# Two graph convolutions as products with a matrix of edge counts, in a kernel of eight layers

## What was changed

The graph is turned into a 3,200 x 3,200 fp32 matrix in DRAM: entry (source, destination) is the number of edges between the two, plus one on the diagonal. Its 41 MB are cleared under the sort; after the sort each run of equal keys gets its length and its address; the diagonal is set by one transfer; and 416 indirect transfers, each with 128 elements of 4 bytes, write the counts (what is not the end of a run goes to a place behind the matrix). 40 of them are issued in the second attention layer, 376 at the start of the slices' stage. A convolution then multiplies the matrix, fetched in strips of 128 sources by 13 or 12 blocks of destinations, by the scaled projected rows, which stay in SBUF, and sums in PSUM over the 25 blocks of sources. The tables, the gathers and the one-hots of the two convolutions go. Lines that go with `gcn_table` are not repeated here.

```diff
+            nc.sync.wait_ge(zeroed.sem, zeroed.at(1))
+            for c in range(NB):
+                nc.sync.dma_start(k.pairs[128 * c:128 * (c + 1), :], e.zero[:, :]).then_inc(
+                    k.pairs_cleared.sem, k.pairs_cleared.up())
+        def pool():
+            nc.gpsimd.memset(e.zero[:, :], 0.0).then_inc(zeroed.sem, zeroed.up())
+        pool()
...
+            sp.wait_ge(stored[0].sem, stored[0].at(1))
+            keys0 = e.sorted[0].rearrange("a j -> (a j)").bitcast(I32)
+            own, above = (keys0[u:u + 53248].rearrange("(p c) -> p c", p=128) for u in (0, 416))
+            sp.dma_start(near[:, 1:417], own).then_inc(neighbours.sem, neighbours.up())
+            sp.dma_start(near[:, 417:418], above[:, 0:1],
+                         allow_slow_non_contiguous=True).then_inc(neighbours.sem, neighbours.up())
+            sp.dma_start(near[1:128, 0:1], own[0:127, 415:416],
+                         allow_slow_non_contiguous=True).then_inc(neighbours.sem, neighbours.up())
             for j, g in enumerate(graphs):
...
+        def pair_counts():
+            dump = float(PADDED * PADDED - 1)
+            step(k, vec.memset(near[0:1, 0:1], 0))
+            step(k, vec.tensor_scalar(carry[:, :], k.pidx[:, :], 416.0, 1.0, ALU.mult, ALU.add))
+            chain(k, vec.tensor_scalar, place[:, :], k.tiles[:, 0:416], carry[:, 0:1], None, ALU.add)
+            vec.wait_ge(neighbours.sem, neighbours.at(3))
+            chain(k, vec.tensor_scalar, pair[:, :], near[:, :], 3, 0xFFFFFF, ALU.arith_shift_right, ALU.bitwise_and)
+            step(k, vec.tensor_scalar(to[:, :], near[:, 1:417], 15, 4095, ALU.arith_shift_right, ALU.bitwise_and))
+            step(k, vec.tensor_scalar(of[:, :], near[:, 1:417], 3, 4095, ALU.arith_shift_right, ALU.bitwise_and))
+            chain(k, vec.tensor_copy, pairf[:, :], pair[:, :])
...
+            vec.tensor_scalar(ends[:, :], k.ident[:, :], start[:, 415:416], None,
+                              ALU.mult).then_inc(ended.sem, ended.up())
...
+            chain(k, vec.tensor_copy, k.pair_at[:, :], first[:, :])
+            step(k, vec.tensor_tensor(last[:, :], to[:, :], of[:, :], ALU.is_equal))
+            vec.wait_ge(joined.sem, joined.at(1))
+            chain(k, vec.tensor_tensor, ends[:, :], k.ps[7][:, 0:128], k.lmask[:, :], ALU.mult)
...
+            chain(k, vec.tensor_tensor, k.pair_count[:, :], start[:, :], last[:, :], ALU.add)
         def vector():
+            pair_counts()
             places(0, 0)
...
+            pe.wait_ge(ended.sem, ended.at(1))
+            mm(k, k.ps[7][:, 0:128], k.ones[:, :], ends[:, :]).then_inc(joined.sem, joined.up())
...
+def send_pairs(k, n):
+    gp, ring = k.nc.gpsimd, k.pair_ring
+    if k.pairs_sent == 0:
+        gp.wait_ge(k.pairs_cleared.sem, k.pairs_cleared.now())
+        gp.wait_ge(k.loops_put.sem, k.loops_put.now())
+    table = k.pairs_at_all.rearrange("(a b) -> a b", b=1)
+    for t in range(k.pairs_sent, k.pairs_sent + n):
+        if t >= len(ring.slots):
+            gp.wait_ge(ring.sem(t), ring.slots[t % len(ring.slots)].now())
+        send(k, table, k.pair_at[:, t:t + 1], k.pair_count[:, t:t + 1]).then_inc(ring.sem(t), ring.up(t))
+    k.pairs_sent += n
...
+    k.pairs_at_all = k.dram("pairs", (PADDED * PADDED + 53248,))
+    k.pairs = k.pairs_at_all[0:PADDED * PADDED].rearrange("(a b) -> a b", b=PADDED)
+    k.pairs_cleared = k.sem("pairs_cleared", 16, lasting=True)
+    k.loops_put = k.sem("loops_put", 16, lasting=True)
+    k.pair_ring, k.pairs_sent = k.ring("pairs_sent", 16), 0
...
+        k.nc.sync.wait_ge(k.pairs_cleared.sem, k.pairs_cleared.now())
+        loops = k.pairs_at_all[0:N * (PADDED + 1)].rearrange("(b p c) -> p b c", b=NB, c=PADDED + 1)
+        k.nc.sync.dma_start(loops[:, :, 0], k.ones[0:N // NB, 0:NB],
+                            allow_slow_non_contiguous=True).then_inc(k.loops_put.sem, k.loops_put.up())
...
         seg_softmax(k, L[:, :], H, 32 if H == 4 else 112, TS, k.m_flags, M[:, :])
+        if H == 1:
+            send_pairs(k, 40)
         seg_mean(k, T, table, k.dlA, L[:, :], acc[:, :], H, kept, M=M[:, :], own=own[:, :, :], x=x)
...
         sb = k.alloc(es)
         sw = sb("sw", [128, NB, 512])
+        send_pairs(k, 376)
...
+class PairChunks:
+    first = 13
+    width = 128 * first
+    R = 6
+    def __init__(self, k, es):
+        self.k = k
+        self.buf = k.alloc(es)("pairs", [128, self.R, self.width])
+        self.fetched = k.ring("pairs_fetched", self.R)
+        self.landed = []
+    def blocks(self, half):
+        return range(0, self.first) if half == 0 else range(self.first, NB)
+    def begin(self):
+        self.landed = []
+        for i in range(self.R):
+            self.fetch(i)
+    def fetch(self, i):
+        half, s = i // NB, i % NB
+        n = 128 * len(self.blocks(half))
+        self.k.nc.sync.dma_start(
+            self.buf[:, i % self.R, 0:n],
+            self.k.pairs[128 * s:128 * (s + 1), self.width * half:self.width * half + n]
+        ).then_inc(self.fetched.sem(i), self.fetched.up(i))
+        self.landed.append(self.fetched.slots[i % self.R].now())
+def pair_sums(k, chunks, xT, W, scale, h3, take, meanwhile=None):
     nc = k.nc
+    vec, act, pe, sp = nc.vector, nc.scalar, nc.tensor, nc.sync
+    R, first, blocks = chunks.R, chunks.first, chunks.blocks
     with ExitStack() as es:
         sb = k.alloc(es)
         k.begin()
         w = sb("w", [128, 2, D])
+        loaded, projected, scaled = k.sem("weights_loaded", 16), k.sem("projected"), k.sem("rows_scaled")
+        used = k.sem("pairs_used")
+        summed, taken = k.sem("block_summed"), k.sem("sums_taken")
+        def slot(b):
+            if b < first:
+                return b // 2, b % 2
+            j = b - first
+            return (7 if j < 2 else j // 2 - 1), j % 2
+        def sums(b):
+            bank, side = slot(b)
+            return k.ps[bank][:, D * side:D * side + D]
+        projection = k.ps[7][:, 0:D]
+        def ends_bank(b):
+            return slot(b)[1] == 1 or b == first - 1
         def sync():
             load_w(k, w, W, loaded)
+            for i in range(R, 2 * NB):
+                sp.wait_ge(used.sem, used.at(i - R + 1))
+                chunks.fetch(i)
+        def project(s):
+            for c in range(2):
+                ins = mm(k, projection, xT[:, c, 128 * s:128 * (s + 1)], w[:, c, :], start=(c == 0), stop=(c == 1))
+            ins.then_inc(projected.sem, projected.up())
         def tensor():
             pe.wait_ge(loaded.sem, loaded.at(2))
+            project(0)
+            for i in range(2 * NB):
+                half, s = i // NB, i % NB
+                if half == 0:
+                    pe.wait_ge(scaled.sem, scaled.at(s + 1))
+                    if s + 1 < NB:
+                        project(s + 1)
+                pe.wait_ge(chunks.fetched.sem(i), chunks.landed[i])
+                for b in blocks(half):
+                    bank, side = slot(b)
+                    if half == 1 and s == 0 and side == 0 and bank != 7:
+                        pe.wait_ge(taken.sem, taken.at(2 * bank + 2))
+                    at = 128 * (b - first * half)
+                    ins = mm(k, sums(b), chunks.buf[:, i % R, at:at + 128], h3[:, s, :], start=(s == 0 and side == 0),
+                             stop=(s == NB - 1))
+                    if s == NB - 1 and ends_bank(b) and b != blocks(half)[-1]:
+                        ins.then_inc(summed.sem, summed.up())
+                ins.then_inc(used.sem, used.up())
         def scalar():
+            for s in range(NB):
+                act.wait_ge(projected.sem, projected.at(s + 1))
+                act.mul(h3[:, s, :], projection, scale[:, s:s + 1]).then_inc(scaled.sem, scaled.up())
         def vector():
+            if meanwhile is not None:
+                meanwhile()
+            for half in range(2):
+                for j, b in enumerate(blocks(half)):
+                    if j // 2 < (len(blocks(half)) - 1) // 2:
+                        vec.wait_ge(summed.sem, summed.at(j // 2 + 1 + first // 2 * half))
+                    else:
+                        vec.wait_ge(used.sem, used.at(NB * (half + 1)))
+                    take(b, sums(b)).then_inc(taken.sem, taken.up())
         sync()
         tensor()
         scalar()
...
-def unit_turned(k, h3, dinv, brow, scale, xT):
+def unit_turned(k, h3, dinv, scale, xT):
...
         xT = sb("xT", [128, 2, 3200])
         dinv = sb("dinv", [128, NB])
         scale = sb("scale", [128, NB])
-        xn = sb("xn", [128, NB * D])
-        brow = sb("brow", [128, D])
-        normed_rows(k, x, xn[:, :], xT)
+        rows = sb("rows", [128, NB * D])
+        rows3 = rows[:, :].rearrange("p (b c) -> p b c", b=NB)
+        brow = [sb("brow", [128, D]) for _ in range(2)]
+        bias_loaded = k.sem("biases_loaded", 16, lasting=True)
+        for i in range(2):
+            load_row(k, brow[i], a[f'L2_gnn_b{i + 1}'], bias_loaded)
```

(120 more changed lines are left out.)

## What the kernel has to compute

```python
loops = jnp.arange(n, dtype=edge_index.dtype)
src = jnp.concatenate([edge_index[0], loops])
dst = jnp.concatenate([edge_index[1], loops])
deg = jax.ops.segment_sum(jnp.ones(src.shape[0], x.dtype), dst, num_segments=n)
dinv = jnp.where(deg > 0, jax.lax.rsqrt(jnp.maximum(deg, 1e-12)), 0.0)
norm = dinv[src] * dinv[dst]

def gcn_conv(h, W, b):
    m = (h @ W)[src] * norm[:, None]
    return jax.ops.segment_sum(m, dst, num_segments=n) + b
x1 = gcn_conv(x, W1, b1)
x1 = x1 / jnp.maximum(jnp.linalg.norm(x1, axis=-1, keepdims=True), 1e-12)
x2 = gcn_conv(x1, W2, b2)
return x2 + x
```

## Where the time went without the edit

| | us |
|---|---|
| median of 3 runs (lowest, highest) | 8006.71 (8005.63, 8016.4) |
| profiled execution | 8003.42 |
| its span | 8002.2 |
| PE busy | 4994.0 (62%) |
| DVE busy | 4606.6 (58%) |
| POOL busy | 4028.6 (50%) |
| ACT busy | 1509.2 (19%) |

### Its profile

One profiled execution on the slowest core, in us unless ns is written; L12 is line 12 of the kernel. 1 busy time (PEld: TensorE's weight loads), 2 busy tenths in 40 slices (PEclk: granted clock), 3 DMA queues, 4 the chain that ended last, 5 costly groups with the idle time before them and its releaser, 6 DMA issues. The chain is left out here.

```text
span 8002.2 us, 74996 instructions
## 1 busy us (share of the span) xinstructions
PE 4994.0 (62%) x20555; PEld 3492.4 (44%) x20556; DVE 4606.6 (58%) x9620; ACT 1509.2 (19%) x4641; POOL 4028.6 (50%) x4046
## 2 busy tenths in 40 slices
PE   0277756677667775557773155556657599463895
PEld 0265534555444444444442144344434244243564
DVE  9877789777896334441116844444453666796322
ACT  1022266222104100001111100000011222362110
POOL 0177720677200037747777677667754477472112
PEclk8588989888897887768885588866655555697898
DMA  0067744477550233323332233333332344465002
GB/s 30 22 199 233 230 143 152 140 233 235 182 174 10 70 118 103 103 82 106 104 97 23 75 105 103 92 97 103 103 73 65 86 137 137 104 181 159 28 31 66
DMA packets 515356, 906.57 MB, mean 113 GB/s; under 512 B 119425, under 2 KB 335963, under 8 KB 514707
## 3 DMA queue, kind: packets, MB, share of 16 engines
q0 software_dynamic: 174384, 410.38, 19.2%
q1 hardware_dynamic: 340579, 491.39, 18.7%
HBM read 671.37 MB, written 229.46 MB: 113 GB/s over the span
## 5 line engine op out<-in xcount | busy, mean ns | idle before, releaser
L167 PE MATMUL ps<-g,oh 128*128 128x256 f32 (+3 forms) x5280 | 1636.4, 471 | 1069.2 <-issue 700.5
L167 PEld LDWEIGHTS ps<-g,oh 128*128 128x128 f32 x5280 | 1217.3, 239 | 1487.9 <-issue 1008.7
L1280 DVE TENSOR_TENSOR h<-h,ps 128x256 f32 x1320 | 556.2, 421 | 960.1 <-PE ps L167 799.9
L171 POOL DMA_INDIRECT g<-gcn,src_m x880 | 868.4, 987 | 370.2 <-issue 267.4
L171 POOL DMA_INDIRECT g<-xl_g,src_m x880 | 853.4, 970 | 303.0 <-issue 246.4
L171 POOL DMA_INDIRECT g<-hx_rel,xtyp x440 | 428.5, 974 | 972.8 <-ACTq L125 839.1
L171 POOL DMA_INDIRECT attr<-attr_rows,ids x440 | 509.8, 1159 | 592.3 <-SPq L127 372.3
L167 PE MATMUL ps<-g,ident 128*128 128x256 f32 x1760 | 508.9, 440 | 300.7 <-DMA g<-xl_g,src_m 300.4
L171 POOL DMA_INDIRECT wide<-gat_rows,src_n x536 | 507.2, 946 | 248.7 <-issue 162.7
L167 PE MATMUL ps<-w,hT 128*128 (+2 forms) x1808 | 518.1, 435 | 170.4 <-ACT hT L2658 170.3
L1547 DVE TENSOR_SCALAR ohT<-rowb,pidx 128x512 bf16<-128x512 bf16 x464 | 167.5, 366 | 642.5 <-PE ps L167 559.3
(11 more groups left out here) (554 smaller groups left out, 8141.7 us busy)
## 6 DMA issues: line engine op xcount, KB each, us to landing
kept_g<-g SPq DMA_DIRECT2D x220, 512.0 KB, 3.3
g<-kept_g SPq DMA_DIRECT2D x220, 512.0 KB, 3.8
rowb<-dst_rows_m SPq DMA_DIRECT2D x81, 512.0 KB
kept_h<-gk SPq DMA_DIRECT2D x110, 264.0 KB, 2.1
g<-kept_h SPq DMA_DIRECT2D x110, 264.0 KB, 2.7
hx_rel<-tb SPq DMA_DIRECT2D x200, 128.0 KB, 1.8
rowb<-dst_rows_n SPq DMA_DIRECT2D x33, 512.0 KB
g<-xl_g,src_m POOLq DMA_INDIRECT x880
```

Source lines behind the costliest of these rows:

```text
L167: return k.nc.tensor.matmul(out, lhsT, rhs, start=start, stop=stop, skip_group_check=True)
L171: return k.nc.gpsimd.indirect_dma_start(out=out, out_offset=None, in_=table, in_offset=bass.IndirectOffsetOnAxis(ap=index, axis=0), oob_is ...
L1280: vec.tensor_tensor(d, d, bank(t), ALU.add).then_inc(added.sem, added.up())
```

## Measured

New time over old: 0.9219, so faster.

The changed kernel takes 7,384.68 us (median of 8 runs, 7,381.78 to 7,391.69); the kernel before took 8,008.09 us (8 runs). The ratio is 0.9219, with a 95% interval of 0.9209 to 0.9229: faster by 623 us. The profiled execution took 7,379.9 us, with a span of 7,378.5.

The account below looks back on a forecast made before the run. GpSimd's gathers paced the old convolutions; TensorE would pace the new ones. Convolutions of 630 to 665 us instead of about 1,245 gain about 600, against 20 to 30 us of preparation and up to 40 of late scatters: 7,435 us, 7,370 to 7,530.

Parts of the forecast that it names:

- That TensorE would be the limit, at full clock, and not the fetch: In the new convolutions: products run back to back at clock 1.00, with the matrix fetched six blocks ahead.
- the forecast's 140: Fetch of the matrix in the convolutions: 41 MB per convolution want about 140 GB/s; the relations' tables moved 152.
- The size of the convolutions: First projection to next stage: 630 to 665 us, where the old stretch took about 1,245; gain about 600.
- The products: Each convolution: 675 products and projections, 293 us at 0.434 us each, or 313 at 0.463.
- The edges: Around the two convolutions: 25 us of norm and transposition between them and 15 to 20 us of edges.
- The preparation on the path: Before the lists: some twenty vector steps and a neighbour load, 15 to 20 us; the diagonal, 5 to 10 us.
- That clearing the matrix lies under the sort: Before the convolutions: clearing the matrix is hidden under the sort; no time was put for it.
- The scatters: 376 in GpSimd's idle time from the slices' stage: 484 to 549 us against about 510 available.
- the lower of the two that had been taken: GpSimd's time per scatter: 987 ns as the old gathers, to 1,159 ns as the attributes', plus 0.30 us between two.
- The rival: Scatters at 3.0 us each hold the relations' gathers back by over 600 us; kernel about 8,050 us; slower 0.04.
- late scatters: Scatters ahead of the relations' gathers finish none to 40 us late.

## Looking back

### Why the prediction was right, and where its sizes were off

**The main cause.** The kernel became faster by 623 us because both graph convolutions stopped waiting for GpSimd. Before, 880 indirect gathers, one every 1.25 to 1.3 us, paced two passes of 568 and 598 us in which TensorE was busy for 293 and 358. With every second gather left out, and everything else kept, the old kernel already took 7,471.8 us against 7,999.0 on the same chip. That run's stage took 744.9 us; how the 108 us from there to the 636.8 of the new kernel divide between shorter passes, tables and fences, no run shows. Now a convolution is 675 fp32 products back to back, 0.432 us each, 297 us with its last sums; the stage went from 1,273.3 to 636.8 us.

**That TensorE would be the limit, at full clock, and not the fetch:** right. The granted clock was 0.97 to 1.00 in the convolutions, and 550.3 us of products had no idle time ahead of them. With 276 of the 625 products of a convolution left out and the whole matrix still fetched, the kernel took 7,149.0 us where the changed kernel takes 7,384.7, and the matrix came in at 200 GB/s. The changed kernel fetches at 120 to 123 GB/s and not at the forecast's 140, as six of its 50 strips are fetched before the products begin.

**The size of the convolutions:** forecast 630 to 665 us from the first projection to the next stage, 1,245 before; measured 609. (The forecast's own terms add up to 626 to 671.) The products are as forecast: 297 and 296 us with their edges, where 293 to 313 had been put for the products alone. The edges were put too high, at 25 us for the norm and transposition between the convolutions and 15 to 20 for starts and ends. The norm took 15.7 us, from 4,897.5 to 4,913.2. It had taken 18.8 us in the kernel before (5,191.2 to 5,210.0), so the 25 were above even the old row; the multiply that made its rows there, 10.5 us on VectorE, now stands in the step that takes the sums from PSUM. The edges of a convolution took 5 us (297 and 296 less 675 times 0.432).

**The preparation on the path:** forecast 15 to 20 us for counting the runs of equal keys and 5 to 10 for setting the diagonal, neither worked out from a row; measured 5.7 us for the counting and under 1 for the diagonal. Without counts and scatters the first layer's norm starts at 360.56 us of the span, with them at 366.22. The counting did take 16.3 us, from 328.15 to 344.43, its load of each key's neighbours included. The forecast added all of it to the path; but VectorE had waited 9.4 us there before, for the lists' own gathers, and the neighbour load and the first 4 us of the steps fall into that wait. A second wait for those gathers, of about 2 us, is gone as well. The diagonal's 3,125 elements were issued in 0.28 us, and nobody waited for them to land; VectorE's wait at the fence behind the issue grew from 0.30 us to 0.63 without the counting and 0.92 with it. From the store of the sorted keys to that norm the run without counts and scatters takes 32.6 us, as the kernel before does.

That clearing the matrix lies under the sort was nearly right. The 25 transfers do: the sort itself runs as long as before. But it starts 2.1 us later, and one step accounts for that: while GpSimd fills the tile of zeros from which the matrix is cleared (2.77 us from 24.52), a cast on VectorE takes 2.63 us that took 0.16 before.

**The scatters:** forecast 484 to 549 us for the 376 in the slices' stage, done between in time and 40 us after the relations' gathers could have begun; measured 485 us and 19 us early. They ran at the pace of the old gathers, the lower of the two that had been taken. The rival, 3.0 us a scatter and a slower kernel, did not come about; no row had shown 3.0 us, and a scatter took 1.29 with the gap behind it. Its mechanism was still the right one to fear: with all 416 at the head of the convolutions' stage the first product started 525 us later and the kernel took 7,899.5 us.

In sum 7,435 us was forecast, 7,370 to 7,530, and the 7,384.7 lies within; the net gain of 572 us was 51 too small. The terms that had been put too high are the stage (by 21 to 56 us), the preparation (by 13 to 24) and late scatters (by up to 40); the 2 us ahead of the sort and the few us that the profiles differ by before the stage and behind it took a little back.

### What to carry to other kernels

When an indirect gather of one row per edge paces a layer, and the graph serves several layers or passes, write the graph once as a dense matrix in an idle stretch of the engine that issues indirect transfers, and let TensorE do the summing: here 625 dense fp32 products took 270 us where 440 gathers had paced 568. The products grow with the square of the number of nodes and the gathers with the edges, so compare the two sums first. Ask also where that engine has been idle: 376 scatters are free in a gap of 504 us, and all 416 cost 525 at the stage that needs them. New steps put in front of a wait that was there already cost less than their sum, here 5.7 us of 16.3; look for that wait before adding them up.

### What the runs showed of the hardware that was not expected

A scatter of 128 elements of 4 bytes and a gather of 128 rows of 1 KB cost GpSimd the same: 999 and 987 ns on average, with 0.30 us between two; they landed after 2.2 and 1.7 us. So the number of indirect transfers, and not their bytes, was the price on GpSimd in this kernel. The Trainium skill, in "DMA: Bandwidth & Descriptors", section "SWDGE vs HWDGE vs iDMA", says that for transfers issued by GpSimd a core of that engine computes the descriptors in software; that 4 bytes and 1 KB took it equally long fits this, and no run here shows the software itself. The Trainium skill, in the same page's section "Specifications", puts transfers under 512 bytes below the line rate, with a read-modify-write; no run here shows either for the scatters. They landed half a microsecond later than the gathers, and GpSimd, with up to 16 of them on their way, did not wait for that: between two there were 0.30 us.

A cast of 128 x 128 elements on VectorE took 2.62 to 2.63 us in the four profiles in which GpSimd filled the tile of zeros (2.77 us) at the same time, and 0.16 us in the two without the fill. No run takes the fill alone away; the two go together in all six profiles.

TensorE's granted clock followed the waits: 0.82 and 0.66 on average in the gathered passes, that is partly at 1.2 GHz; 0.94 and 0.99 in the same passes with half of the gathers; 0.97 to 1.00, nearly all at 2.4 GHz, back to back.
